# Issuing every second load of adj from GpSimd instead of SP

## What was changed

The pieces of adj with odd place in the list (25 of the 51) are issued by GpSimd, on its own DMA queue, each after the same wait on `rest_ready` as before. SP skips these and issues all else: the other 26 pieces, the loads of x, h and the direct pieces, and the stores. Sizes, places in the ring and the order in which ACT, DVE and PE take the loads stay the same.

```diff
+BY_POOL = [load for n, load in enumerate(load for load in LOADS if load[0] == "adj") if n % 2]
...
         @block.sync
         def _(sp):
             for load in LOADS:
-                what, n = load
+                if load in BY_POOL:
+                    continue
                 if load in RAW_NEEDS and RAW_NEEDS[load]:
 
                     sp.wait_ge(rest_ready, RAW_NEEDS[load])
...
-                sp.dma_start(raw_of(load), source).then_inc(landed[load], 16)
+                sp.dma_start(raw_of(load), source_of(load)).then_inc(landed[load], 16)
...
             nc.gpsimd.memset(minus_half[:, :], -0.5).then_inc(minus_half_ready, 1)
+
+            for load in BY_POOL:
+                if RAW_NEEDS[load]:
+
+                    pool.wait_ge(rest_ready, RAW_NEEDS[load])
+                pool.dma_start(raw_of(load), source_of(load)).then_inc(landed[load], 16)
 
             pool.wait_ge(minus_half_ready, 1)
             for u in range(2):
```

More of the change, by code:

```diff
@@ L252, in chunks_of, with source_of @@
             return slice(UNITS[u][1], UNITS[u][2])
+        def source_of(load):
+            what, n = load
+            if what == "own":
+                return x_own[:, own_columns(n)]
+            if what == "late":
+                return x_late[:, late_columns(n)]
+            return adj[ENDS[n] - P * columns(n):ENDS[n]].rearrange("(p w) -> p w", p=P)
         @block.sync
```

## The computation

```python
# x: 8192 x 128, adj: 8192 x 8192, h: 8192 x 128, all fp32
def reference(x, adj, h):
    y = x + 0.9 * (adj @ x) + 0.1 * h
    m = mean(y, axis=-1); v = var(y, axis=-1)
    return (y - m) / sqrt(v + 1e-5)
```

## Where the time went without the edit

| | |
|---|---|
| time, median of 3 runs | 133.03 us (132.27 to 133.97) |
| the profiled execution | 133.93 us, span of its slowest core 131.8 us (cores 128.9 to 131.8) |
| busy, share of the span | PE 78%, DVE 67%, ACT 58%, GpSimd 8% |
| read from HBM | 38.27 MB; 294 GB/s over the span |
| chain that ended last | waits for the transfers of adj 56%, PE 17%, ACT 11%, DVE 9% |

### Profiler output for the unedited kernel

The page is one execution under the profiler, slowest core; times in us unless marked ns, Lnnn a source line. Parts: engine busy times, 40 slices in busy tenths (PEclk is TensorE's granted clock), DMA queues, the critical chain, the costliest instruction groups (busy, mean ns, idle before and its releaser), DMA issues.

```text
span 131.8 us, 1381 instructions; the slowest of 8 cores (128.9 to 131.8 us)
## 1 busy us (share of the span) xinstructions
PE 103.3 (78%) x488; PEld 82.6 (63%) x488; DVE 88.7 (67%) x84; ACT 76.5 (58%) x70; POOL 10.8 (8%) x26
## 2 busy tenths in 40 slices
PE   0009799759393999999658959999999989999960
PEld 0007477447262788766535737888866779889960
DVE  0027295559073999867676959868677869789762
ACT  4133755290509578663566766586666776678731
POOL 3000000000000000000000000000000002953700
PEclk9999999995999599999999999999999999999999
DMA  2999999999999999999999999999999999997121
GB/s 74 150 291 318 385 317 339 333 332 339 325 352 316 305 350 337 313 352 350 308 333 347 330 336 344 307 327 335 318 323 326 320 330 305 310 311 235 64 77 40
DMA packets 9366, 38.88 MB, mean 295 GB/s; under 512 B 1040, under 2 KB 1936, under 8 KB 7184
## 3 DMA queue, kind: packets, MB, share of 16 engines
q1 hardware_dynamic: 9360, 38.80, 90.5%
HBM read 38.27 MB, written 0.52 MB: 294 GB/s over the span
## 4 chain that ended last, share of the span: by engine, by line
DMA 56%; PE 17%; ACT 11%; DVE 9%; issue 2%; SPq 2%; DVEq 0%; ACTq 0%
DMA raw<-adj 56%; PE acc L532 10%; ACT head L378 9%; DVE rest L476 7%; PE tail L532 6%; SPq L267 2%; PE rows L583 1%; ACT late_head L378 1%; DVE residual L397 1%; DVE late_rest L476 1%; ACT normed L389 0%; DVE centered L495 0%; DVE stats L424 0%; PE rows L574 0%; PE rows_low L574 0%
## 5 line engine op out<-in xcount | busy, mean ns | idle before, releaser
L476 DVE TENSOR_TENSOR rest<-raw,head 128x1024 fp32r<-128x1024 f32 (+4 forms) x51 | 77.6, 1547 | 31.3 <-ACT head L378 26.3
L378 ACT CAST head<-raw 128x1024 fp32r<-128x1024 f32 (+4 forms) x51 | 66.2, 1309 | 43.2 <-DMA raw<-adj 29.1
L532 PE MATMUL acc<-head 128*128 128x512 f32 x56 | 17.2, 430 | 12.0 <-ACT head L378 12.0
L532 PEld LDWEIGHTS acc<-head 128*128 128x128 f32 x56 | 10.5, 202 | 17.6 <-ACT head L378 15.9
L532 PE MATMUL acc<-head,rest 128*128 128x512 f32 x56 | 18.5, 414 | 0.0
L532 PE MATMUL acc<-rest,head 128*128 128x512 f32 x56 | 18.2, 408 | 0.0
L532 PE MATMUL acc<-head,own_head 128*128 128x512 f32 x16 | 7.1, 535 | 11.0 <-ACT head L378 10.9
L532 PE MATMUL tail<-head,late_head 128*128 128x256 f32 x52 | 13.9, 296 | 1.0 <-ACT head L378 1.0
L532 PE MATMUL tail<-head,late_rest 128*128 128x256 f32 x52 | 13.2, 282 | 0.0
L532 PEld LDWEIGHTS acc<-rest,head 128*128 128x128 f32 x56 | 11.2, 201 | 2.6
L532 PEld LDWEIGHTS acc<-head,rest 128*128 128x128 f32 x56 | 11.1, 199 | 2.6
(11 more groups left out here) (65 smaller groups left out, 66.5 us busy)
## 6 DMA issues: line engine op xcount, KB each, us to landing
raw<-adj SPq DMA_DIRECT2D x14, 1152.0 KB, 18.3
raw<-adj SPq DMA_DIRECT2D x25, 512.0 KB, 19.6
raw<-adj SPq DMA_DIRECT2D x3, 1024.0 KB, 13.3
raw<-adj SPq DMA_DIRECT2D x7, 256.0 KB, 16.6
raw<-x_late SPq DMA_DIRECT2D x3, 512.0 KB, 17.7
own<-x_own SPq DMA_DIRECT2D x2, 256.0 KB, 8.3
residual<-h SPq DMA_DIRECT2D x1, 384.0 KB, 22.6
last_x<-x_late SPq DMA_DIRECT2D x1, 256.0 KB, 19.1
```

The source lines that it names most:

```text
L378: nc.scalar.copy(head_of(load), raw_of(load)).then_inc(head_ready, 1)
L476: nc.vector.tensor_tensor(rest_of(load), raw_of(load), head_of(load).bitcast(fp32), ALU.subtract).then_inc(rest_ready, 1)
L532: last = nc.tensor.matmul(bank, x_part(i, first + j), ring[:, at + cols.start:at + cols.stop], start=opens, stop=closes and ends)
```

## Forecast, written ahead of the run

The prediction took the transfer engines to bound the kernel from about 10 us on. It summed 133.0 us before, 0 for the split itself and 1.0 for both ends to 134.0 us, with a range of 130.8 to 141.0 us.

## On the chip

The kernel now needs 3.7% more time.

The changed kernel took 138.18 us (median of four runs, 137.58 to 139.68) beside 133.5 us for the kernel before on the same chip (median of four, 132.27 to 134.48). The ratio of 1.037, with a 95% interval of 1.031 to 1.042, is of the fast executions alone; the profile after is of the one of 139.68 us, which is over 1.5% longer than the fastest and does not count as fast. Its slowest core (core 3) spans 137.5 us; the median of the cores is 135.0 us on both dies, against 129.5 us before.

The account below looks back on a forecast made before the run.

Parts of the forecast that it names:

- the transfer engines are the bound: Whole kernel from about 10 us on: transfer engines' share 0.99 or more at 323 to 341 GB/s, other engines partly idle.
- two queues make them no faster: Loads of adj: bytes unchanged, and the issuing engine does not speed saturated transfer engines; no issue gap to remove, change 0.
- a load may land later only by its neighbour's own transfer: Neighbouring adj loads in two queues: the earlier may land later by up to about 1.6 us for 512 KB at 323 GB/s.
- the 18 us queue hides this in the middle: Middle of the kernel: the queue of 18 us hides the later landing; it can show only at start and end.
- GpSimd's own work is nothing: GpSimd between its issues of adj loads: its own work there was put at nothing.
- The way to a clear loss that was named: 512 KB stage: DVE starves GpSimd's issues, 25 at 3 us each; odd loads late, 141 us or more; slower by over 2%: 0.35.
- the two ends cost about 1 us: Start and end of the kernel: later landing and overtaking can show there, counted as about 1 us for both.
- the direct pieces did not overtake: End of the kernel: SP no longer holds direct loads behind the odd pieces, so they may overtake; within the 1 us.
- The sum of 134.0 us: Whole kernel: 133.0 + 0 + 1.0 = 134.0 us.
- no clear change being the likeliest: Whole kernel time: within 2% given 0.54, slower by over 2% 0.35, faster by over 2% 0.11.
- The range, 130.8 to 141.0 us: Whole kernel: predicted time between 130.8 and 141.0 us around 134.0 us.

## Afterwards

### Why the prediction was right about the bound and wrong about the order

The main cause, outright: the change splits one ordered stream of loads over two queues, and the pieces no longer land in the order in which ACT, DVE and PE must take them. With the change a 512 KB piece issued by GpSimd lands 11.6 us after its issue and one issued by SP after 19.1 us. The odd pieces lie in SBUF some 7 us before their turn, and the transfer time that brought them early is missing from the even ones. Piece 18, which SP issues, lands at 83.7 instead of 77.1 us on the slowest cores (medians of the cores 82.6 and 76.7 us); on the slowest core PE starts it 6.7 us late, hardly waits after that, and ends 5.8 us later than before, although the last loads come in as early as before (at 121.7 to 123.8 us over the cores, against 121.7 to 123.6 us). With all loads issued by GpSimd, in one queue and in order, the ratio fell from 1.037 to 1.010.

- That the transfer engines are the bound and that two queues make them no faster: right. Their share stayed at 0.99 to 1.01 from 10 us on, at 301 to 337 GB/s in the stretches shown.
- That a load may land later only by its neighbour's own transfer, about 1.6 us, and that the 18 us queue hides this in the middle: this is the step that failed. The shift was about 6 us, because the two queues are not equally long. The engines took about as many packets from each (256 and 249 from 14 to 26 us, 163 and 172 from 26 to 32 us), but SP's queue also held the loads of x and h, whose packets are smaller (in the second stretch 0.56 MB came through SP's queue and 1.42 MB through GpSimd's). When the four loads of x_late (1792 KB) moved to GpSimd, so that both queues carried nearly the same bytes, SP's pieces were the early ones, by 4.3 to 6.0 us, and the ratio stayed at 1.035. That the count of packets decides which queue falls behind fits these two runs; no run changed the size of the packets alone. And a long queue hides nothing of this: it covers a late issue, not a late landing. Before, nearly every load after piece 12 landed in the moment in which ACT wanted it (33 waits of ACT on adj, 29.1 us), so there was no slack in the order.
- That GpSimd's own work is nothing: right for its issues. They took about 0.54 us each, 13.5 us for all 25, also in a stretch in which DVE was busy 8.91 of 10 us.
- The way to a clear loss that was named, DVE starving GpSimd's issues until the odd loads land late, at 141 us or more: the loss came, but not by that way. The odd loads land early, the even ones late. No issue took more than 0.75 us, where 3 us were assumed. The Trainium skill, "SBUF — State Buffer", section "SBUF: two separate sides", warns that while DVE runs an operation in a 2-port mode, GpSimd cannot write the descriptors of its DMAs; no run here shows such a delay. Nor is any run a test of it: DVE's long operation here is a tensor_tensor subtract, and no row shows whether it runs in such a mode.
- That the two ends cost about 1 us: the start costs nothing. With only pieces 1, 3, 5 and 7 on GpSimd, piece 1 landed 3 to 4 us later than before and the ratio was 0.995; PE has enough idle time after it to catch up. At the end the direct pieces did not overtake: with the change they still land after the last piece of adj on every core, at 121.1 to 123.8 us as before (121.1 to 123.6 us).
- The sum of 134.0 us, no clear change being the likeliest: too low by 4.2 us. Beside the 133.5 us measured with it the changed kernel lost 4.7 us, most of it by the failed step, and the 1 us added for the two ends was not spent.
- The range, 130.8 to 141.0 us: the measured 138.18 us lies inside it, but by luck. Its upper end stood for slow issues by GpSimd, which did not occur; pieces landing out of order had no price in it.

The Trainium skill, "DMA: Bandwidth & Descriptors", section "Issuing engines are not separate DMA queues", says that issuing from several engines saves only the sequencer's time, which is usually small beside the transfer. The trace agrees: no gap between transfers was there to be saved, at a share of 1.00 before and after. That the split can also cost time is what the ratio of 1.037 with two queues and of 1.010 with one shows.

What stays open: no run kept the order fully with two queues over the whole kernel. With the loads of x_late shared between the queues the odd pieces lay 2.5 to 3.5 us before their turn and the ratio was 1.025; making each queue wait for the other starved the engines (share 0.85, ratio 1.048). A price of two queues by themselves, if there is one, is not in the transfers: with the change the last load lands when it did before, and with all loads of x_late on GpSimd's queue it lands at 119.1 to 121.3 us, beside 119.0 to 122.2 us with only four pieces there on the same chip, while the ratios are 1.035 and 0.995. How the 1.025 divides between late landing and PE's lower clock after its wait was not separated.

### What to carry to other kernels

Loads that are used in a fixed order belong in one queue when the transfer engines are full: a second queue added no rate here and let some loads pass others. A long queue protects against late issues only; whether an order can be disturbed is read from how long a load lies landed before it is used, and here that was 0.1 to 0.4 us. Where two queues are needed, compare their median times to landing for loads of one size: the difference between them is the lead that one has over the other. To balance two queues, count their packets and not only their bytes; the runs here suggest this, none tests it alone.

### What the runs showed of the hardware that was not expected

- Two queues that both hold loads share the transfer engines by packets, not by bytes: from 26 to 32 us 163 packets of SP's queue brought 0.56 MB and 172 of GpSimd's 1.42 MB.
- GpSimd's queue carried all 38.28 MB of the loads at a ratio of only 1.010, with an issue of about 0.53 us per load.
- A lead between two queues lasts: with the odd pieces from 19 on alone moved to GpSimd, the first of them landed 17.5 us before the next piece of SP's, and some 46 us later they still landed about 3 us before their neighbours; the ratio was 1.065.
- An idle stretch of PE cost more than itself here. After four microseconds (82 to 86 us) in which PE was busy for only 1.2 us, it was granted 0.53 of its clock from 86 to 88 us and 0.61 from 88 to 90 us, that is mostly the lower of its two levels, 1.2 GHz, and products that had taken 2.86 us took 4.44 us.
